# A fused two-layer graph network on one core: chunked segment maxima, fewer one-hots on one engine, an accumulation moved to TensorE

## The edit

- **Front.** `first_x` issues the six first feature loads on SP before `er["sync"]`. The three loads of the join tables (`joins`, `joinf`, `entry`) become `join_tables`, called behind the `typerows` load; `emptied` is raised before them.
- **Edge stages.** `link_loads` (four DMAs on SP) brings the nodes' ids and the penalties in rows of one group of steps (56 or 28 rows), and `link_gates` (five operations on DVE) makes gates from them.
- **Joins.** The line is cut into those 56 (28) rows of 8 x 32 (4 x 64) entries. DVE scans forwards and backwards within the rows, the rows' ends go through PE onto H partitions, two scans of 112 (56) entries run there, the result returns through PE, is put at the rows' ends, and both row scans run again. After exp, small matmuls (`tile_position` by quarter or half of the partitions) turn the weights to tiles. POOL makes the one-hots of even triples only, ACT those of odd ones with |a| and relu(1 - a), three triples of them ahead of exp. All centring matmuls stand inside the loop. In the second layer the last DVE add (L2200) is gone, and POOL adds x1 and the norm's bias for the first seven groups (`behind`).
- **First node stage.** The reciprocal is split, and the folding of the output weights (L1543 to L1550) is called at turn 1 of the loop instead of ahead of it.
- **Last stage.** DVE normalizes the first accumulator and POOL the second (`norm2`); PE accumulates both in one transposed bank. x plus bias is added by a matmul with the identity into `p_m`, so `first` is gone; ACT squares and DVE scales from PSUM (`p_m` has three buffers, z too). The outputs are written a turn later, ahead of the squares.

The core of the diff:

```diff
+    def load_x(sp, b):
+        if b >= XT:
+            sp.wait_ge(projected, b - XT + 1)
+        sp.dma_start(xt[b % XT], io["xT"][:, b * BN:(b + 1) * BN]).then_inc(x_in[b % XT], 16)
+
+    def first_x(sp):
+        for b in range(XT):
+            load_x(sp, b)
+
+    def on_sync(sp, join_tables):
         sp.dma_start(qm[BN:P, :, :], bc(k.d_typerows, 1, NBP)).then_inc(type_rows_in, 16)
-
-        def load_x(b):
-            if b >= XT:
-                sp.wait_ge(projected, b - XT + 1)
-            sp.dma_start(xt[b % XT], io["xT"][:, b * BN:(b + 1) * BN]).then_inc(x_in[b % XT], 16)
 
...
+                tab["first_x"](sp)
                 er["sync"](sp)
-                tab["sync"](sp)
+                tab["sync"](sp, er["join_tables"])
+                er["joins_loaded"](sp)
...
+                def inverse_sums(b0, b1):
+                    v(V.tensor_scalar(rd[:, b0:b1, :], acc[:, b0:b1, D:W0], 1e-30, None, ALU.max))
+                    v(V.reciprocal(rd[:, b0:b1, :], rd[:, b0:b1, :]))
+
+                early = groups[2][0]
+                inverse_sums(0, early)
                 norm(0)
...
+                    if it == 0:
+                        inverse_sums(early, NBP)
+                    if it == 1:
+                        fold_outputs()
...
+def link_loads(nc, k, sp, LS):
+    NG, E = k.sz.steps // LS, 2 * LS
+    ids = k.d_ent[0].rearrange("(g t) k -> g (t k)", t=LS)
+    sp.dma_start(k.link_id[0:NG, 0:E], ids).then_inc(k.links_in, 16)
+    sp.dma_start(k.link_id[0:NG - 1, E:E + 1], ids[1:NG, 0:1], allow_slow_non_contiguous=True).then_inc(k.links_in, 16)
+    sp.dma_start(k.link_id[NG - 1:NG, E:E + 1], ids[0:1, 0:1]).then_inc(k.links_in, 16)
+    sp.dma_start(k.link_pen[0:NG, 0:E], k.d_ent[1].rearrange("(g t) k -> g (t k)", t=LS)).then_inc(k.links_in, 16)
+def link_gates(nc, k, dve, v, LS, H, due):
+    V = nc.vector
+    NG, E = k.sz.steps // LS, 2 * LS
+    dve.wait_ge(k.links_in, due)
+    cut = k.link_cut[0:NG, 0:E]
+    v(V.tensor_tensor(cut, k.link_id[0:NG, 1:E + 1], k.link_id[0:NG, 0:E], ALU.not_equal))
+    v(V.tensor_scalar(cut, cut, -BIG, None, ALU.mult))
+    v.did(V.tensor_reduce(k.link_min[0:NG, :], k.link_cut[0:NG, 0:E - 1], AX.X, ALU.min))
+    v.did(V.tensor_copy(k.link_of[0:NG, 1, 0:H], k.link_cut[0:NG, E - 1:E].broadcast_to([NG, H])))
+    v.settle()
+    v(V.tensor_copy(k.link_of[0:NG, 0, 0:H], k.link_min[0:NG, :].broadcast_to([NG, H])))
...
+                for b in range(0, triples, 2):
+                    for j in range(b * JB, (b + 1) * JB):
+                        last = nc.gpsimd.tensor_scalar(oh(j), k.iota[:, 0:BN], k.apart[:, j:j + 1], 0.0, ALU.add, ALU.is_equal)
+                    last.then_inc(built_p, 1)
+                if behind is not None:
+                    behind(pl)
 
             @block.vector
             def _(dve):
                 V = nc.vector
                 v = Chain(dve, vec)
+                V.memset(line_gate[:, 0:1], -BIG).then_inc(spread, 1)
+                v(V.memset(gate[:, :], -BIG))
+                v.did(V.tensor_copy(by_head(gate[:, 0:H * E])[:, :, 1:E], bc(k.link_cut[0:NG, 0:E - 1], 1, H)))
+                dve.wait_ge(lined, 1)
+                v(V.tensor_tensor(top[:, :].rearrange("g (h t k) -> g h t k", h=H, k=2),
+                                  p_top[0:NG, 0:2 * P].rearrange("g (k h t) -> g h t k", k=2, h=H),
+                                  bc(k.link_pen[0:NG, 0:E].rearrange("g (t k) -> g t k", k=2), 1, H), ALU.add))
+
+                def sweep(of):
+                    v(V.tensor_tensor_scan(fwd[:, :], gate[:, 0:H * E], of[:, :], -3 * BIG, ALU.add, ALU.max))
+                    return V.tensor_tensor_scan(most[:, ::-1], gate[:, 1:H * E + 1][:, ::-1], fwd[:, ::-1], -3 * BIG, ALU.add, ALU.max)
+
+                sweep(top).then_inc(swept, 1)
+                dve.wait_ge(ends_out, 1)
+                dve.wait_ge(gated, 1)
+                v(V.tensor_tensor_scan(line_fwd[:, :], line_gate[:, 0:2 * NG], p_ends[0:H, 0:2 * NG], -3 * BIG, ALU.add, ALU.max))
+                V.tensor_tensor_scan(line[:, ::-1], line_gate[:, 1:2 * NG + 1][:, ::-1], line_fwd[:, ::-1], -3 * BIG, ALU.add, ALU.max)\
+                    .then_inc(line_swept, 1)
...
+                dve.wait_ge(carried, 1)
+                dve.wait_ge(swept, 1)
+                v(V.tensor_tensor(ends(most), ends(most), p_back[0:NG, 0:2 * H].rearrange("g (j h) -> g h j", h=H), ALU.max))
+                v(sweep(most))
+                V.tensor_tensor(top[:, :], top[:, :], most[:, :], ALU.subtract).then_inc(below, 1)
...
-                if len(acc) == 2:
-                    v(V.tensor_tensor(acc[0], acc[0], acc[1], ALU.add))
...
+                def onehots(b):
+                    for j in range(b * JB, (b + 1) * JB):
+                        A.activation(oh(j), k.iota[:, 0:BN], ACT.Abs, bias=k.apart[:, j:j + 1]).then_inc(k.far, 1)
+                    far["n"] += JB
+                    act.wait_ge(k.far, far_from + far["n"])
+                    for j in range(b * JB, (b + 1) * JB):
+                        last = A.activation(oh(j), oh(j), ACT.Relu, bias=k.one[:, 0:1], scale=-1.0)
+                    last.then_inc(built_a, 1)
+
+                far_from = 0 if tag == "0" else len(odd) * JB
+                for b in odd[:AHEAD]:
+                    onehots(b)
                 act.wait_ge(below, 1)
-                nc.scalar.activation(ids[:, :], ids[:, :], ACT.Exp).then_inc(exps, 1)
-                if centre is not None:
-                    for n, (c, m) in enumerate(centre.chunks()):
+                A.activation(top[:, :], top[:, :], ACT.Exp).then_inc(exps, 1)
...
+                for q in range(QN):
+                    for h in range(H):
+                        last = M(p_w[q * E:(q + 1) * E, h * TE:(h + 1) * TE], by_head(top)[:, h, :], k.iden[0:NG, q:NG:QN],
+                                 start=True, stop=True, tile_position=(0, q * E))
...
+    def shift_group(self, b, n):
+        self.nc.gpsimd.tensor_tensor(self.xn[:, b:b + n, :], self.x1[:, b:b + n, :], bc(self.nb[:, :], 1, n), ALU.add)\
+            .then_inc(self.residual, 1)
+
+    def shift(self, pl):
+        pl.wait_ge(self.loaded, self.count)
+        for b, n in self.groups[:BEFORE]:
+            self.shift_group(b, n)
...
+                def norm2(t):
+                    b, n = groups[t]
+                    if t >= 2:
+                        pl.wait_ge(turned, t - 1)
+                    nc.gpsimd.tensor_tensor(ag2[t % 2][:, 0:n, :].rearrange("p b (h d) -> p b h d", h=H1),
+                                            acc[1][:, b:b + n, 0:D].rearrange("p b (h d) -> p b h d", h=H1),
+                                            bc(rd[:, b:b + n, :], 3, D // H1), ALU.mult).then_inc(normed2, 1)
+
+                pl.wait_ge(inverted, 1)
+                norm2(0)
+                norm2(1)
                 pl.wait_ge(folded, 1)
                 for t, (b, n) in enumerate(groups):
                     u = t % 2
                     if t >= 2:
-                        pl.wait_ge(y_made, t - 1)
+                        pl.wait_ge(summed, t - 1)
                     nc.gpsimd.tensor_tensor(xb[u][:, 0:n, :], w.x1[:, b:b + n, :], bc(w.bo[0:BN, :], 1, n), ALU.add).then_inc(biased, 1)
-                    if t >= 2:
-                        pl.wait_ge(z_made, t - 1)
-                    nc.gpsimd.tensor_tensor(xn[u][:, 0:n, :], w.x1[:, b:b + n, :], bc(w.nb[:, :], 1, n), ALU.add).then_inc(residual, 1)
+                    if at(t + 2):
+                        norm2(t + 2)
+                    if at(t + BEFORE):
+                        w.shift_group(*groups[t + BEFORE])
 
...
+                        pe.wait_ge(normed2, it + 1)
                         for j in range(n):
-                            last = nc.tensor.transpose(p_t[u][:, j * BN:(j + 1) * BN], ag[u][:, j, :], k.iden[0:BN, 0:BN])
+                            nc.tensor.matmul(p_t[u][:, j * BN:(j + 1) * BN], ag[u][:, j, :], k.iden[0:BN, 0:BN], start=True, stop=False)
+                            last = nc.tensor.matmul(p_t[u][:, j * BN:(j + 1) * BN], ag2[u][:, j, :], k.iden[0:BN, 0:BN], start=False, stop=True)
                         last.then_inc(turned, 1)
                     if at(it - 1):
                         t = it - 1
                         u, n = t % 2, groups[t][1]
+                        m = p_m[t % 3]
+                        pe.wait_ge(biased, t + 1)
+                        if t >= 3:
+                            pe.wait_ge(z_made, t - 2)
+                        nc.tensor.matmul(m[0:BN, 0:n, :], k.iden[0:BN, 0:BN], xb[u][:, 0:n, :], start=True, stop=True)
                         if t == 0:
                             pe.wait_ge(folded, 1)
                         pe.wait_ge(lifted, t + 1)
-                        if t >= 2:
-                            pe.wait_ge(y_made, t - 1)
                         for j in range(n):
```

(3 more changed lines are left out.)

252 lines of the change are left out of this document (135 added, 117 removed).

## The program it belongs to

```
# layer 0 (per edge): attention with a decay and a hyperbolic distance
logits  = alpha * euclid + (1 - alpha) * hyp
seg_max = segment_max(logits, dst)
ex      = exp(logits - seg_max[dst])
agg     = segment_sum(v_src * (ex / segment_sum(ex, dst)[dst]), dst)
x = ln(x + agg @ Wo + bo);  x = ln(x + gelu(x @ Wf1 + bf1) @ Wf2 + bf2)
# between the layers: x = layernorm(x0 + layer0(x0))
# layer 1 (per edge)
combined = leaky_relu(x_src[src] + x_dst[dst] + e, 0.2)
logits   = einsum('ehd,hd->eh', combined, att)
attn     = exp(logits - segment_max(logits, dst)[dst]) / max(segment_sum(..)[dst], 1e-12)
agg = segment_sum(x_src[src] * attn, dst) @ W_out + b_out
agg = agg * (1 + 0.5 * tanh(gamma)) + beta;  y = x + agg;  y = (y - mean(y)) / sqrt(var(y) + eps) * norm_w + norm_b
# at the end: x = layernorm(x + layer1(x))
```

## The kernel as it stood

| | us |
|---|---|
| median of 3 runs (lowest, highest) | 3026.40 (3021.32, 3028.61) |
| the profiled execution: own time, span | 3021.77, 3020.0 |

### Its profile

One profiled execution on the slowest core, in us unless ns is written; L12 is line 12 of the kernel. 1 busy time (PEld: TensorE's weight loads), 2 busy tenths in 40 slices (PEclk: granted clock), 3 DMA queues, 4 the chain that ended last, 5 costly groups with the idle time before them and its releaser, 6 DMA issues. The chain is left out here.

```text
span 3020.0 us, 48755 instructions
## 1 busy us (share of the span) xinstructions
PE 2351.1 (78%) x11946; PEld 1789.6 (59%) x11946; DVE 2355.8 (78%) x5817; ACT 1376.8 (46%) x4189; POOL 1851.2 (61%) x1956
## 2 busy tenths in 40 slices
PE   4895999999999999996599666666766776776644
PEld 1343777777777777775345455666666665665633
DVE  7554899999999999998578556777777677777768
ACT  2552555555555555554266543443333333443206
POOL 2003777777777777773500277777777777777374
PEclk9776999999999999997799888888888888888765
DMA  6577777777777777773101333333333333333131
GB/s 123 118 235 221 209 204 207 203 204 203 205 203 204 205 206 204 204 204 108 28 20 34 81 83 86 85 82 75 84 85 85 85 85 85 84 72 85 29 62 43
DMA packets 254085, 387.12 MB, mean 128 GB/s; under 512 B 70688, under 2 KB 169546, under 8 KB 250100
## 3 DMA queue, kind: packets, MB, share of 16 engines
q0 software_dynamic: 86432, 239.62, 30.5%
q1 hardware_dynamic: 132662, 130.96, 17.2%
q10 hardware_dynamic: 34718, 13.43, 1.8%
HBM read 342.88 MB, written 40.92 MB: 127 GB/s over the span
## 5 line engine op out<-in xcount | busy, mean ns | idle before, releaser
L1906 POOL DMA_INDIRECT pair<-d_table,pair x884 | 840.0, 950 | 509.0 <-issue 254.8
L1113 POOL DMA_INDIRECT pair<-d_table,index x884 | 842.9, 953 | 278.6 <-issue 256.5
L2073 PE MATMUL e_p_x<-pair,iden 128*128 128x264 f32 x884 | 335.2, 466 | 314.9 <-issue 236.5
L1342 PE MATMUL e_p_x<-big,e_oht 128*128 x1768 | 455.9, 380 | 0.0
L2031 ACT COPY pair<-e_p_r 122x264 f32<-122x264 f32 x442 | 165.1, 374 | 634.6 <-PE e_p_r L2100 632.1
L1934 DVE SCALAR_TENSOR_TENSOR e_prod<-e_p_x,e_att 128x512 f32<-128x512 f32 x221 | 152.7, 691 | 298.9 <-PE e_p_x L2075 263.6
L1342 PEld LDWEIGHTS e_p_x<-big,e_oht 128*128 128x128 f32 x1768 | 337.7, 191 | 46.6
L2073 PEld LDWEIGHTS e_p_x<-pair,iden 128*128 128x128 f32 x884 | 155.3, 219 | 348.6 <-issue 300.5
L2075 PEld LDWEIGHTS e_p_x<-big,e_oht 128*128 128x128 f32 x1768 | 325.2, 228 | 44.2
L2075 PE MATMUL e_p_x<-big,e_oht 128*128 x1768 | 325.5, 315 | 0.0
L1288 ACT COPY e_bound<-e_p_r 122x272 f32<-122x272 f32 x442 | 164.4, 384 | 325.4 <-PE e_p_r L1366 295.3
(11 more groups left out here) (366 smaller groups left out, 4086.8 us busy)
## 6 DMA issues: line engine op xcount, KB each, us to landing
e_node<-d_node SPq DMA_DIRECT2D x28, 960.0 KB
e_node<-d_node SPq DMA_DIRECT2D x111, 240.0 KB
d_table<-pair SPq DMA_DIRECT2D x54, 360.0 KB, 4.3
pair<-d_table,index POOLq DMA_INDIRECT x884
pair<-d_table,pair POOLq DMA_INDIRECT x884, 2.6
e_feat<-in_edge_attr ACTq DMA_DIRECT2D x442, 16.0 KB
e_feat<-in_edge_attr SPq DMA_DIRECT2D x442, 16.0 KB
e_gate<-d_gate SPq DMA_DIRECT2D x84, 64.5 KB
```

What stands on the lines that cost most here:

```text
L1113: nc.gpsimd.indirect_dma_start(rows[:, c % RQ0 * QS + t, 0:3 * D], None, k.d_table0, bass.IndirectOffsetOnAxis(ap=k.index0[:, c * QS + t:c ...
L1342: last = M(x[:, t, :], oht[c % 3][:, t * P:(t + 1) * P], qm[:, bass.ds(of[t], 1), :], start=False, stop=True, skip_group_check=True)
L1906: nc.gpsimd.indirect_dma_start(rows[:, r, :], None, k.d_table1, bass.IndirectOffsetOnAxis(ap=index1[:, c * QS + t:c * QS + t + 1], axis=0))\
L2073: M(x[:, 2 * h:2 * h + 2, 0:W], k.iden[:, :], rows[:, r + 2 * h:r + 2 * h + 2, :], start=True, stop=False)
```

## A guess before measuring

POOL's indirect gathers pace both edge stages (2305 of 3020 us), leaving 715 us to win from. Seven stage terms sum to -51.4, own time 2970.4; plus 4.6 us to the median, forecast 2975 us, range 2958 to 3000.

## Measured

The kernel now needs 1.6% less time.

The changed kernel takes 2974.75 us (median of 4 runs, 2965.26 to 2984.51) against 3023.86 (4 runs, 3021.14 to 3028.61): a ratio of 0.9839, 95% interval 0.9816 to 0.9862. The forecast was 2975 us. A sum of seven terms can be right because its terms are. Here the front's term is wrong and errors of the other sign cancel it, and the last stage's term is right by a working that is not. The profiled execution took 2973.83 us, span 2972.0.

| stage | before | after | measured | predicted |
|---|---|---|---|---|
| front | 267.5 | 265.6 | -1.9 | -9.1 |
| first edge stage | 1155.1 | 1156.8 | +1.7 | +0.5 |
| first join | 63.5 | 53.4 | -10.1 | -8 |
| first node stage | 229.8 | 227.7 | -2.1 | -3 |
| second edge stage | 1150.5 | 1147.8 | -2.7 | 0 |

The account below looks back on a forecast made before the run.

Parts of the forecast that it names:

- the front's term: Front: earlier feature loads remove PE's wait of 9.14 us; -9.1 us, bounds -2 and -14.
- the last stage's term: Last stage: DVE's groups come closer, less a longer head; -5.3 us, bounds -10 and +5.
- I take the whole wait away: Front: step counting all of PE's 9.14 us wait for the feature loads as saved time.
- front and first edge stage fail: Rival: front gains only 2 us, meeting other transfers, and POOL stands at its ring (+5); 2986 us, 10%.
- The 64 small instructions: First join: small matmuls turning weights to tiles, priced at 4.3 us by sixteen in 1.08 us; bounds 3 and 7.
- its three parts: Second join: shorter head (-12.6 us), no merge (7.58 us), loop no longer waiting for POOL's one-hots; sum -26.5 us.
- one distance of 4.6 us: Last stage: DVE's time from group to group falls from 5.23 to 4.6 us over 12 full turns.
- the price of POOL's work: Second join and last stage: contention with DVE makes POOL's operations take 1.73 us instead of 1.26.
- PE at half clock: Rival, last stage: clock stays 0.50, PE needs 6.6 us a group, stage grows 16 to 21; about 2998 us, 12%.
- POOL's slower operations: Rival: at 1.73 us each, POOL's operations end the second join 3 us later; 2981 us, 15%.
- The slow case: Rival, last stage: each of 26 instructions a group costs some 0.5 us at half clock; +109, about 3089 us, 1.5%.
- the signs named ahead: Checks: first edge stage starting near 258 us; last stage's multiplies 4.6 us apart, 6 or more meaning wrong.

Follow-up runs that it names:

- the eleven traces with early features: Profiled executions of the changed kernel and its edited variants that issue the first feature loads early; PE's first feature matmul at 126.6 us on average.
- Q twice: Changed kernel with the front's Q matmul made twice (54 more matmuls); front 284.0 us against 265.6, span 2989.6 us.
- both series: Two separate timings of the changed kernel: medians 2974.75 and 2969.97 us, against 3023.86 and 3025.05 for the kernel before.
- the thirteen traces: Profiled executions of the changed kernel, its repetition and eleven runs of edited variants; spans from 2966.7 to 2995.7 us.
- one-hots on POOL: Changed kernel with all 66 one-hots of both joins on POOL, none on ACT; first join 53.7, second join 54.0, span 2984.8 us.
- the six traces that leave the join as changed: Changed kernel, features late, a repetition of each, narrow Q and Q twice; second join and last stage together 118.5 to 120.8 us.
- 14 adds ahead: Changed kernel with all fourteen POOL adds of x1 and bias in the second join instead of seven; join 46.4, last stage 75.0, span 2970.2 us.
- merged accumulators: Changed kernel with DVE merging both accumulators at the second join's end again, `norm2` and its four matmuls out; join 45.9, last stage 80.0, span 2975.1 us.

## Afterwards

### Why the prediction was right, and where it was not

- **Front: wrong.** The step that failed is "I take the whole wait away". The wait went, PE's first feature matmul came 7.1 us earlier in the profile and 5.6 on average over the eleven traces with early features, and the stage ended 1.9 us earlier. From there on PE sets the pace (Q twice), and its clock decides how long the same 102 us of work last. PE's idle time is spread over many small waits, 20 to 27 us with or without the long one. The prediction had read the front's later waits as DVE's and ACT's affair and never summed PE's work. It also gave the wait to the wrong part of the change: with the features behind the type rows PE waits only 1.3 to 2.3 us, since these were issued 6.4 us earlier themselves and PE came to them 4 us later. The rival "front and first edge stage fail" had the number of this half (-2), but by a wait for other transfers, and with the features early PE does not wait for them in any trace. What stays open is how the kernel before spreads: it has a single trace of its front (267.5 us), and the timed medians of both series (49.1 and 55.1 us apart) leave room for a few microseconds of gain on average.
- **First edge stage: within noise.** +1.7 in the profile, but the thirteen traces with the new loads reach from 1153.3 to 1157.7 around the 1155.1 of before. Counted 0.5; nothing speaks for a cost.
- **First join: right, one term mis-sized.** The 64 small instructions cost 3.03 us, counted 4.3, and ACT's one-hots 0.32 each, counted 0.37, so that exp waited 0.1 us for them instead of over 1; with the first add at 16.3 instead of 17.6 us. The price by the transposes was misread: the earlier trace rows has 14 instructions in 1.66 us, not 28, and would give 7.6 us for 64. What was not seen: ACT's share of one-hots does nothing in this join (53.7 us without it).
- **First node stage: right.** Its first `add1` came 8.7 us behind the start instead of 11.7, as counted. The stage as a whole took 224.9 to 228.6 us in the thirteen traces, 229.8 before.
- **Second edge stage.** 2.7 us less in the profile, and in the other twelve traces 1149.0 to 1152.8 around the 1150.5 of before: the 2.7 us are this one execution's, and nothing that the change explains.
- **Second join: right, by its three parts.** The head 13.4 us shorter (counted 12.6), the merge 7.6, the loop's tail the rest; one-hots on POOL gives 14.7 us back for the tail and POOL's place behind it. That POOL ends the stage was in the text, and shown in the profile, where DVE waits 2.2 us; in three of the six traces that leave the join as changed x1 landed earlier (28.0 to 28.8 us behind the start) and DVE ended the join itself, at 37.4 to 37.9 us. The head's part is read from the traces; no run put the old long lines back. POOL's 33 one-hots took 23 us, counted at most 33: beside the new head's short operations the longest of them takes 1.1.
- **Last stage: the sum right, the working not.** Counted was one distance of 4.6 us. It is 5.4 to 6.1 for the first four, 4.23 once POOL has only two operations a group, and less at the end. The failing step is the price of POOL's work: I put it on POOL (1.73 instead of 1.26) and none of it on DVE. 14 adds ahead shows that DVE pays. The 4.6 had too little for the first groups and too much for the others. For these I had kept the small shift operation at its 0.43 us of before, which held a wait for POOL already, and it takes 0.16 alone (0.73 to 1.14 beside POOL; rows further down). I had also added 0.2 for reading PSUM, and the multiplies take 1.13 us as before. That the mean came to 4.7 is luck. PE's work was counted too low as well: 3.3 us a group at full clock, and the trace has 3.8, which leaves PE 0.4 us of rest in a group of 4.23. The head grew by 2.0 us (14.9 to the first multiplies, 12.9 before), counted 3.1.
- **Rivals.** PE at half clock did not come: the clock read 1.00 in most of the stage, and 0.83 with four matmuls a group fewer (merged accumulators). POOL's slower operations came in part (1.26 to 1.79 us), and it was DVE that they made late. The slow case has no support in any trace: the sixteen short instructions of a group follow each other 0.11 us apart at full clock.
- **The total** came out right partly by errors that cancel: +7.2 in the front, -2.7 in the second edge stage, -2.1 in the first join. The stages' sum missed by 3.4 us, and the 4.6 us that I added from the profiled execution to the median were 0.9 here, which hid it: that the forecast of 2975 met 2974.75 is luck to that extent. (The terms at their better bounds make 2958, the end of the range, and not the 2955 beside it.) Of the signs named ahead, the first edge stage did not begin near 258 us (265.6), and the fourth distance of the last stage, 6.06, passed the 6 that was to mean wrong.

### What to carry to other kernels

A long wait of one engine is worth its length only if that engine, or who waits for it, has nothing else that fills it later; sum the engine's work to the next barrier, at the clock it is granted, before taking the wait off. An operation that goes to an idle engine can be paid for on the busy one: look at the busy engine's durations beside it, in the trace, and put such work where the busy engine reads PSUM or waits. An engine that is busy throughout is not waiting for the one whose clock fell, however well the two numbers go together. And when a stage is bounded by PE at a clock that comes and goes, judge an edit by the PE work it removes and by repeated traces, not by one stage's length.
